# The same pieces of work in a new order on five engines

### Which function is being tuned?

```python
q = rope((xn @ Wq + bq).reshape(B, T, 16, 8)); k = rope(xn @ Wk + bk); v = xn @ Wv + bv   # xn = layernorm(x)
att = softmax(causal(einsum('bthd,bThd->bhtT', q, k) / sqrt(8)))
x = x + layernorm(einsum('bhtT,bThd->bthd', att, v).reshape(B, T, 128) @ Wo + bo)
xf = layernorm(x)
combine = top 2 of softmax(xf @ router_w), as weights per token and expert
routed = sum over e of combine[e] * (silu(xf @ w1[e]) @ w2[e])
shared = sigmoid(xf @ shared_gate_w) * ((silu(xf @ gate) * (xf @ up)) @ shared_down)
out = x + layernorm(routed + shared)
```

### Which lines change?

The strings of letters are replaced on all five engines (and SP). Each string has the same letters as before, so that each engine has the same pieces, and within a stream the order is kept; what changes is how the streams are merged. Cut to the first and the last lines of each engine (each cut line stands for lines that differ in the same manner; a Y at the front of VectorE's string is a piece without an instruction):

```diff
     "PE": """
-        AKAAKAKAAMKMMTMMMMTMAMSKMSAMVAMSKMSMSVTMSMVMAMKMMSMSMSMVSMMSVMSTMAVMAMKMMSSMSVMTSMSVMAMSAMSVMSAMSVMS
...
-        HMSVMSTMHSMVMSYYMSVMSYHMSVMSYHMSVMSYOMSYHSVMSVHMSYYMYHSYYYMSVHMYOSVTYOSYHSYVSYYVOSHSDSVDSDHSVSHSVDSQ
-        EESVHSYYEWOWSWVSHYSVYYSHYSVHSYYOVOYHYYYYYYYODDDHHHYYHHHDQEEYYHYYYHEYHWHYWYWHY""",
+        AKAAKAAKAMMKMTMMMMTMAMKMSAMSAMSVKMSMVTMSMSMMVMAMSMSMKSMMSMSVTMVMASMAMVMSMKSMSVMSTMVMSAMSAMSVMSASMVMS
...
+        HMSVMSTYSMHMSVMSYMVSMYHSMVMSYHSMVSMOSMYHSYVVMSHMYYYYMSHYSMVSHYMOSVTSOHYSYYYSYYVOSHSVDSDVDSHSVSHSVDSQ
+        ESHESYYVSEWOSVWHSYYWHSYYSHYSOOYHVVVYODYYDYDYHHYYYHYYHHHDQEHEYYHEYHWHYWHYYYWYY""",
     "ACT": """
-        AAAAAKAAAAAAAKAAAAAAASSVSKASASSAAAVAASSSSSSVKASASSAASAASASSSSVASASSSSSAAASASSAVSSSASASSSSSOOOOSSSVSO
-        OOOSOSSOAHSAASASSSSOSSHSSVHSSHSSHSSSSHSSSSHSSSSHSVSSVSSSHSHVSSSSSKSVSYSYYYSOOOOSASSOOOOSKSOSOVSHSSSO
...
+        AAAAAAAKAAAAAAAKAAAAASSSVKASASSAAAAVASSSSSSVSAKSASSAAAASASSSSVSASSASSSSAASAASAVSSSASASSSSOOSOOSSSOOS
+        OVOSOSSSOSSSHSSOSSHSSVHSSHSSSAHSSHSSSSSSHSASSHSVSSVSSSAHSVSSSASSKSYYYSVSYOSOOOSHASSOOOSOKSOSOSVSSHSO
...
     "DVE": """
-        CCAACCYYYYYYYYYKAAAAKAAAMMAMMMTMMMMMMMMTMMMMMKMMAMMAMMAMMMMATMMMMMMMMMMMMMMMMMMMMMMKMTMMMAMMAMMMMAMM
...
+        YCAACCCKAAAAAKAAMAMMMMMTMMYMMYMMMTMMMMMKMYAMYMAMAMMMMMATYMMMMMMMYMMMMMMMMMMMMMKMMMTMMAMMMAYMMMAMMMA
...
     "POOL": """
-        CAKKAAAAKKAAATATKKAAAATKKTAAAATAAAATAOAAOOTOATTYYYTYYYTYYTKKYTOYOYOKKOTYYYYYOTOYOOYYYTTYYYYTYYTYYTYY
...
+        CAKAAAAKKAAAKATTKAKAATATAKKAAATAAAATAAOAOOTOTYYYTAYYYTTYYKTYKOYOKTOOKYTYYYYOYTOYOOYYYTYYTYYYYTYTTOYT
...
     "SP": """
-        LLLLLCNNLALRRATRTRVLATVRLTVATLRVAOTLOVONTRVOOTVTTTRVTOVROVAOTVYNRVOTOOVOOTRVNOOTTVYTTRTVVOOVOTVNAVTR
...
+        LLLLLALCRRTLTARTALLNRVTTVVVROATOORVLTVOOTTNRTNVVTOVVOTORVLATRVROTOVOAOOTNOVOTTVRTTVOOOTVYVTRTYVANOVO
...
```

More of the change, by code:

```diff
@@ L143 @@
-        EESVHSYYEWOWSWVSHYSVYYSHYSVHSYYOVOYHYYYYYYYODDDHHHYYHHHDQEEYYHYYYHEYHWHYWYWHY""",
-    "ACT": """
-        AAAAAKAAAAAAAKAAAAAAASSVSKASASSAAAVAASSSSSSVKASASSAASAASASSSSVASASSSSSAAASASSAVSSSASASSSSSOOOOSSSVSO
-        OOOSOSSOAHSAASASSSSOSSHSSVHSSHSSHSSSSHSSSSHSSSSHSVSSVSSSHSHVSSSSSKSVSYSYYYSOOOOSASSOOOOSKSOSOVSHSSSO
[L147 to L150, removed]
@@ L151 @@
-    "DVE": """
-        CCAACCYYYYYYYYYKAAAAKAAAMMAMMMTMMMMMMMMTMMMMMKMMAMMAMMAMMMMATMMMMMMMMMMMMMMMMMMMMMMKMTMMMAMMAMMMMAMM
[L153 to L161, removed]
+        AKAAKAAKAMMKMTMMMMTMAMKMSAMSAMSVKMSMVTMSMSMMVMAMSMSMKSMMSMSVTMVMASMAMVMSMKSMSVMSTMVMSAMSAMSVMSASMVMS
@@ new lines @@
+        MSVSMSMSMVSMTSMVSMVMSAMVMSAMSAMSVMSMOSMVMSMSMSMMSVMSTSVMSVMVMMSMSMOMSMSOMSHSMVSVSVSMVSMOSMVSMHMSVMST
+        MMVMTMHMYYMSYYTSMHSMVMSYHSMVMSYYMSHMSVMSVMSTYYSMVSMHMSVMSYYMSVMSHMSVMSTYYSMVMSKYMSVMSHMSYVMSHMSYMSYY
+        SMVTSMKSMOVSVMSKSMMVMSASMASVMSMKSMOMSOVSVSHMSVVMSTOSMVMSHMSVMSHMSVMSHMSVMSHMSVMSYYMSYMSMVMSOMSVTYYYH
+        MSMYHSMYMSYVVMSYMSVMOSMYOMSHYSYVSVMYSMSMVOSMHMMYHMVTSMYYYMSTHMSVMSMVMHMYSMYTSMHSMYYMSVMSVMSHMSVMSYYM
+        STVMSHMSVMSHMSVMSYYMSVMSTYMSVMSMHSMVMSHSMVMSYMSVMSTMSVMSHMSVMSOYMVSMKYYSMHSVMYSMSMYSAMSYKVMSYYMSTVMS
@@ new lines @@
+        OMSOMSVHSVMSSVSMVMSVMSOMSHVSMHSMVMSHMSVMSHMSYMYSVMTVMSYHMYYMHYMYYSMOYYSMHSMVSMVMSHYMYYYYMSYHSMVSMASM
+        YOYSTVOSMKSVMSHVSVOSHMSVMSTMSVMSAMSVTMSYHMSVMSAMSVMSYMHMSVMSYTMSVMSKYMSVMSHMSVMSYMYSMVMTSMYYSMVMSHMS
+        VMSHMSVMSHMSYVMSYTMSVMSHMSVMSYOYMSVMSHSMYSMYVMSMSMYMSVVMSYYSMTVMSYMSOSMOHMSVMSVSVMSSMVSMOMSVMSHMSVMS
+        HMSVMSTYSMHMSVMSYMVSMYHSMVMSYHSMVSMOSMYHSYVVMSHMYYYYMSHYSMVSHYMOSVTSOHYSYYYSYYVOSHSVDSDVDSHSVSHSVDSQ
+        ESHESYYVSEWOSVWHSYYWHSYYSHYSOOYHVVVYODYYDYDYHHYYYHYYHHHDQEHEYYHEYHWYHWHYYYWYY""",
@@ new lines @@
+    "ACT": """
+        AAAAAAAKAAAAAAAKAAAAASSSVKASASSAAAAVASSSSSSVSAKSASSAAAASASSSSVSASSASSSSAASAASAVSSSASASSSSOOSOOSSSOOS
+        OVOSOSSSOSSSHSSOSSHSSVHSSHSSSAHSSHSSSSSSHSASSHSVSSVSSSAHSVSSSASSKSYYYSVSYOSOOOSHASSOOOSOKSOSOSVSSHSO
+        SSHSSHSVSHSSHSSSSSSHSOOOOSSVSHOOSOOOSSOSSSHSOHSHSSSHSYYYYVHSSSSHSSHSSSSHSSHSSSSSVSHSVSHSSSVSSSHSSVSS
+        SSOSOOOSSASKSOOOOSOHSASOVSYYSYSYHSSSOSHVSHSSHSSASHASSHHSASSAHSOOOOVHSSSSOOAOOSOSSHOSYYYSHYSOSHSSSVSS
+        SHSSSSAHSASSSKSSHSSSVSSVSHSSHSVSHSSSSHSSVSSSSOOHSOOSSVSSSOOOOSOSYYOYSYSSSHSSVOSSHSSHSSSHSSSHSVSHSSSS
+        HOOOOHSSHSSOHOOOOSSOHSSOSHSVYYSDYYSHSSHSDSQESHESSESHSOOHSSHOOOOSHHVODHHHHHYYDYQYHEHEEHHYHY""",
@@ new lines @@
+    "DVE": """
+        YCAACCCKAAAAAKAAMAMMMMMTMMYMMYMMMTMMMMMKMYMAMYMAMAMMMMMATYMMMMMMMYMMMMMMMMMMMMMKMMMTMMAMMMAYMMMAMMMA
+        MMMMMTMMMMMAMMMMAMMMAMMMMMMMYAMMMTMMMMOMMMMMMMAMMAMMMMMMOMMOMOMMMMMMMMMAMTOMOMMMMMMMMMMMMMMMMOMMOMMM
+        HMMMMMMMMHMMMTMMMMMTMMMMHMAMTMMMMMHMMMMMHMMMMMMHMMTMMMMMMMMMHMMMMMHMMTMMMMMKMMMOMMMHMMHMMMMYMMTMYMYM
+        OYOOMMKMMMMMMOOMMAMYMMMMMMMOMOMHMTMMMMMYMMHMMMMHMMMYMHMMMMYMOMHMMMMMMYMMMOOTMMOMHMMMMYMMOMOMMMHMMMMM
+        OMMOYMMMMHMMMMMHMMHMMMTMMYMMTMYMMHYMMMMMMHMMTMMMMMYMYMMHMMMMYMMYHMMTMMMYMHMMMMMMMMYHMMMMTMMMMMMHMMMM
+        MOMMHMMMMMTMMMMHMMMOMMMKOMYYMOMMMMHMMMAMMOMOMMYTMMMMMOYMOMMMMYYYMMHMYMAMMAHMMMMYHMMMMHMMYMMMMHMMMTMY
+        OMYMHYMMMHMMMMOOMOMMMMHMMMHMMOMOMMHMMMMMYTYYOMOKHMMMMHMMTMYMYMMMAMMYTMMYMHMMMAMMMYMMMMMHMMMMTYMMMMMY
+        MMMHMMMMMMMMMMMTMMMMHMMMMYHMMMOHMMMMMMTMMMMHMMOMMOMMMOMMHMMMMMMMMMOMMOMMTMMYMYMYMOMMMMMOMMYMMYHMMMMM
+        MMHMMMYMMHMTMMMMMMMOMHMMMMHMMMMHMMOOMYOMHYMMMYMHOMMOHMYMHMMMTYOOHYYHDDDHDYDHYDQOQEEHEWYOOOYHWWHOOHOO
+        HWDWDYDYHHYDYYDHYHDYHHYYYQYQHYEHEEYHYWHYWHYWWYYW""",
@@ L162 @@
     "POOL": """
-        CAKKAAAAKKAAATATKKAAAATKKTAAAATAAAATAOAAOOTOATTYYYTYYYTYYTKKYTOYOYOKKOTYYYYYOTOYOOYYYTTYYYYTYYTYYTYY
-        TOKKOYOAAOATYYAYYYYTYOYYOYOOYTYKKYTTYYYAAAYTYTYYYTOOYOTOYYTYYYYOYYOYOYOYTYYDDYYYYOYOWOYOYYDYDYYYYYYY
-        YYYYWYY""",
+        CAKAAAAKKAAAKATTKAKAATATAKKAAATAAAATAAOAOOTOTYYYTAYYYTTYYKTYKOYOKTOOKYTYYYYOYTOYOOYYYTYYTYYYYTYTTOYT
+        YYOKKYOAOAYTAYAYYYTYYOYOYOYOYTYYKTTYYAAYATYKTYYYTYOOYOOTYYTYYYYYOOYOYOYTYYYDDYYYOOYOYOYYWYDYDYYYYYYW
+        YYYYYYY""",
     "SP": """
-        LLLLLCNNLALRRATRTRVLATVRLTVATLRVAOTLOVONTRVOOTVTTTRVTOVROVAOTVYNRVOTOOVOOTRVNOOTTVYTTRTVVOOVOTVNAVTR
@@ L168 @@
-        RYOOOVOOTVNTYOOTVTARTRVVTOVOOTVNNNVTYVOOOTOOVTOOOYOOWOOYWY""",
+        LLLLLALCRRTLTARTALLNRVTTVVVROATOORVLTVOOTTNRTNVVTOVVOTORVLATRVROTOVOAOOTNOVOTTVRTTVOOOTVYVTRTYVANOVO
+        OOTOYRNVVTROOVATRTNRTVOVTOVVOTYVTOONVONTYOVONTOOOYOOWOOWYY""",
 }
```

### What did one profiled run look like?

How to read it: one execution, slowest core, us unless ns; L and a number is a source line. 1 busy time by engine, 2 the same in 40 slices (tenths; PEclk the granted TensorE clock), 3 DMA queues, 4 the chain that set the end, 5 groups by cost and what they waited for, 6 DMA issues and landing times. The chain is left out here.

```text
span 738.3 us, 13142 instructions
## 1 busy us (share of the span) xinstructions
PE 628.8 (85%) x4474; PEld 255.9 (35%) x4474; DVE 556.0 (75%) x1321; ACT 427.0 (58%) x593; POOL 254.4 (34%) x441
## 2 busy tenths in 40 slices
PE   3478778768999899898999989998999789989874
PEld 1232222212343332433333422542334224425453
DVE  3176778876877877688888968878888888758465
ACT  1225357565466667474666668377766776675421
POOL 2344133230432420533332432552522315525221
PEclk9968889988999989999999979999999999999968
DMA  7212102110301213112101034004110041040020
GB/s 218 67 54 65 41 28 78 36 42 1 136 2 48 67 55 131 37 41 98 53 22 48 19 66 168 18 20 149 46 50 23 20 132 54 1 153 10 5 79 12
DMA packets 48662, 44.17 MB, mean 60 GB/s; under 512 B 9957, under 2 KB 45267, under 8 KB 47571
## 3 DMA queue, kind: packets, MB, share of 16 engines
q1 hardware_dynamic: 48595, 43.33, 19.4%
HBM read 35.01 MB, written 7.84 MB: 58 GB/s over the span
## 5 line engine op out<-in xcount | busy, mean ns | idle before, releaser
L1148 DVE TENSOR_REDUCE nmx<-psM 128x1 f32<-128x512 f32 (+3 forms) x608 | 372.5, 657 | 79.9 <-PE psM L881 62.4
L749 ACT ACTIVATE pT<-psS 128x1024 f32<-128x1024 f32 x288 | 294.5, 1023 | 168.6 <-PE psS L906 167.0
L917 PE MATMUL psO<-pT,vx 128*32 128x512 f32 x1152 | 158.2, 624 | 1.5 <-ACT pT L749 1.4
L906 PE MATMUL psS<-QT,KT 64*128 64x512 bf16 x576 | 115.0, 396 | 21.8 <-ACT pT L749 17.1
L881 PE MATMUL psM<-KT,QT 56*128 56x512 bf16 (+3 forms) x768 | 119.4, 342 | 11.9 <-DVE nmx L1148 11.9
L666 POOL TENSOR_TENSOR hb<-hb,cb 128x512 f32<-128x512 f32 x63 | 79.3, 1269 | 128.2 <-DVEq L1251 104.6
L877 PE MATMUL psM<-tri,identb 64*128 64x128 bf16 (+2 forms) x704 | 61.4, 255 | 20.7 <-DVE nmx L1148 20.3
L962 PE MATMUL psY<-w,hb 128*128 128x128 f32 x480 | 75.4, 293 | 0.5 <-POOL hb L666 0.5
L957 PE MATMUL psX<-x2T,w 128*128 128x512 f32 (+1 forms) x128 | 71.1, 639 | 5.1 <-DVE hb L1242 3.4
L962 PEld LDWEIGHTS psY<-w,hb 128*128 128x128 f32 x480 | 62.2, 195 | 24.8 <-issue 23.2
L812 ACT ACTIVATE hb<-psX 128x512 f32<-128x512 f32 (+1 forms) x72 | 41.0, 570 | 46.2 <-PE psX L957 43.9
(11 more groups left out here) (194 smaller groups left out, 579.7 us busy)
## 6 DMA issues: line engine op xcount, KB each, us to landing
cb<-c_scr SPq DMA_DIRECT2D x7, 2304.0 KB, 10.1
QT<-q_scr SPq DMA_DIRECT2D x192, 32.0 KB
q_scr<-qp SPq DMA_DIRECT2D x8, 384.0 KB, 2.4
QT<-nmp SPq DMA_DIRECT2D x192, 2.0 KB
o_scr<-osb SPq DMA_DIRECT2D x120, 18.0 KB
xt<-x SPq DMA_DIRECT2D x8, 256.0 KB, 2.8
xr<-x SPq DMA_DIRECT2D x7, 256.0 KB, 2.8
oT<-o_scr SPq DMA_DIRECT2D x7, 256.0 KB, 3.5
```

The source lines that it names most:

```text
L749: nc.scalar.activation(pT[:, n % SLOTS, :, QS * r:QS * (r + 1)], psS[:, :, :].rearrange("p k (h t) -> p (k h) t", t=QS), ACT.Exp, scale=fl ...
L906: m = mm(out[k], KT[side(k), b % 2, P * kt:P * (kt + 1)], QT[side(k), :, t0:t0 + QS], start=kt < i, stop=True)
L917: m = mm(psO[32 * r:32 * (r + 1), :], vx[:, b % 2, kt, :], pT[:, n % SLOTS, HR * r:HR * (r + 1), :], start=(kt == 0), stop=(kt == i))
L1148: v.tensor_reduce(cut[:, HS * k + heads[0]:HS * k + heads[-1] + 1], max_bank(b, n)[:, 0:len(heads) * (hi - lo)].rearrange("p (h k) -> p h ...
```

### How fast was the old version?

| | |
|---|---|
| time, median of 3 runs | 732.99 us (732.63 to 735.13) |
| the profiled execution | 740.04 us, span 738.3 us |
| TensorE busy | 628.8 us (85%) |
| VectorE busy | 556.0 us (75%) |
| ScalarE busy | 427.0 us (58%) |
| GpSimd busy | 254.4 us (34%) |
| TensorE busy in 0 to 60 us | 7.5 + 9.9 + 15.1 of 3 x 20 us |
| TensorE busy in 200 to 600 us | 91.2, 93.7, 94.4 and 91.6 of 100 us each |
| TensorE busy in 700 to 739 us | 14.7 of 20 and 8.8 of 19 us |

### What was predicted before the run?

TensorE was taken to set the pace in the middle, chains of dependent small pieces at both ends. The sum was made of gaps: 733 + 6 - 5 - 3 = 731 us, range 720 to 742.

### Did it help?

The kernel now needs 7.2% more time.

The kernel after takes 787.7 us (median of 4 runs, 784.6 to 790.9) against 734.1 us for the kernel before in the same comparison: a ratio of 1.072, 95% interval 1.064 to 1.080. It is slower by some 54 us, where 731 us were forecast. The profiled execution of before was in the slow state (740.0 us against some 733), so the two spans (782.0 and 738.3 us) lie closer together than the times, and a lag worked out against it comes out some 7 us too small by its end.

What follows compares the result with a forecast made beforehand.

Steps and rivals of the forecast that it cites:

- The start: First units: a_split behind a_lo puts the second a_kT near 48 us and the first T near 49.5; +6 us.
- The middle: Between the ends: ScalarE's normalisation bursts, cut up, save a tenth to a fifth of TensorE's 42.5 us weight-load waits; -5 us.
- The end: Scratch tile's chain: last values under the routing chain, output pieces in the f chain's gaps, last hidden piece earlier; -3 us.

### Why was the prediction wrong?

The forecast was 731 us, in three terms: 6 us lost at the start, 5 us won in the middle, 3 us won at the end. (With the middle at nothing its terms add up to 736 us, where it says about 737.)

**The main cause.** TensorE, busy 85% of the span before, is held by pieces that GpSimd and SP run for it, and the new order put these behind other pieces that were waiting for something else. Two kinds of move account for some 70% of the loss. On GpSimd, a_split (it splits the keys of a unit of 512 tokens into parts; 1.5 us of work, in the last of eight units with its inputs there for 37 us) was put behind a_lo (the last step of the queries), T (the turned maxima) and o_w (the experts' hidden layers times their routing weights), so that TensorE's transpose of the keys, a_kT, found it missing: with a_split directly behind the step that makes its input again (a_rope, in six units) the kernel took 768.3 us instead of 787.7. On SP, evacuations (stores of a finished tile) and turned maxima were put between o_inv and o_dT (the store of the inverse softmax sums and the load that brings them back for the projection), so that o_dT went out up to 10.9 us behind o_inv instead of 2.0: with these four letters back alone it took 766.5 us. With both back it took 748.6 us, so that the two losses, 19 and 21 us, add up to the 39 measured together, of the 54 in all. That SP's string does this by itself was seen the other way round too: the kernel before with only SP's string exchanged took 756.4 us, against 731.4 us.

**The rest.** After both edits a loss of 2.3% stays (1.5 to 3.2%), and after one more move of a T on GpSimd 1.7% (744.9 us, 1.2 to 2.3%). In the trace some 9 us of this are waits in front of the first o_y (the experts' second layer) of three units. The chain from o_cT (TensorE's transpose of the routing weights) over two DMAs to o_w takes 14 to 15 us, and TensorE's own new order leaves only 10 to 13 us of other work in that stretch. This part was read from traces; no run put TensorE's pieces back alone, nor those of VectorE or ScalarE, so that their share is not shown.

**The start.** The step was that a_split behind a_lo delays the second a_kT to 48 us and the first T to 49.5, a loss of 6 us that nothing takes back. It was right in its steps too: a_lo ended at 46.1 us, 1.4 us later than before where about 1.5 were said, a_kT and T started at 47.7 and 49.2 us, ScalarE's first exponential was 8.8 us late, and the lag (how much later the same exponential starts than in the profile of before) was still 6.4 us at the 175th of 288. With a_split put back in the six units the first exponential was 2.6 us late.

**The middle.** This is the step that failed. It priced one kind of move, ScalarE's cut-up bursts, at 5 us off TensorE's waits for the exponentials, and put the other moves between the start and the end at nothing. The one that it priced can hardly be blamed: the weight loads' wait, on which it rested, went from 42.5 to 46.7 us, but the matmuls' own from 17.1 to 11.9 us. In all six kernels with the new strings of TensorE, VectorE and ScalarE this is 11.9 to 14.6 us, and with SP's new string alone 17.3. What it put at nothing is what cost the time: between the 181st and the 265th exponential the lag grew from 6 to 51 us. It did not ask of the later units what it had asked at the start. The letter of the last unit's a_split made the same move as those of the first two, and cost TensorE a wait of 8.2 us at 548 us. In SP's string the letters between o_inv and o_dT could be read as well. The price of a misplaced piece there is not its own duration but the wait of whatever stands in front of it: two evacuations are eight DMAs of some 0.3 us each, but they held o_dT for 10.9 us, since the second waits for ScalarE. Whether the middle won anything beside this stays open: with both kinds of move taken back the 175th exponential came 6.9 us ahead of that in the profile of before, which was itself some 7 us longer than usual.

The traces also show why such waits did not stay local: the chain runs in circles. At 548 us a_kT waits for GpSimd, GpSimd for a buffer that DMAs of SP have to free, SP for a_send (the store of the queries), and a_send for GpSimd's a_lo. While TensorE stands, the maxima and exponentials behind it stand too (VectorE was idle for 9.4 us there), and that time is lost to them, since in each engine's string nothing may overtake. The Trainium skill says the same of the structure, under "Trainium Architecture — The Big Picture", "Inside one NeuronCore": each engine has its own stream of instructions, and they meet only through semaphores. The trace agrees: a_kT's wait ends with the last step of a_split on GpSimd (L630), and in the 8.2 us no row of a matmul starts, although o_y and M behind a_kT follow within 1.5 us of it.

**The clock.** Part of the cost came behind the stalls. The matmuls of V (L917, eight of them) in the kernel after, just ahead of and behind the wait of 8.2 us:

```profile
546.58 1.06 PE L917 MATMUL psO<-pT,vx 128*32 128x512 f32 x8
559.11 1.93 PE L917 MATMUL psO<-pT,vx 128*32 128x512 f32 x8
```

The granted clock was 1.00 (2.4 GHz) from 536 to 548 us and 0.50 (1.2 GHz) from 553 to 562, after TensorE had stood idle, and the same eight matmuls took 1.93 us instead of 1.06. The mean granted clock of 500 to 600 us is 0.91, against 1.00 before. The Trainium skill has these two levels for a busy and an idle TensorE ("TensorE: Matmul & The Clock Gate", Part 1); this trace agrees. How much of the 54 us is the clock's stays open: over the whole span its mean is 0.938 against 0.941 in the profile of before, which has low stretches in other places, and TensorE was busy 9 us longer.

**The end.** The forecast of 3 us won, behind the start of the last scratch tile, came out in size: from the last matmul of its f_split to the end of the span it was 41.6 us before and is 38.3 us now. It is 38.3 to 38.9 us in all six kernels with the new strings of the computing engines, and 42.3 us with SP's new string alone; which of the moves made it was not separated. The granted clock is 0.85 there against 0.73 before, which the forecast did not speak of, so that the size may be partly luck. The lag fell more, from 51 us at the 265th exponential to 44 at the end, but TensorE is busy only 79 us behind that exponential instead of 86, so that a part of this is work that now stands ahead of it.

### What carries over to other kernels?

When the order of in-order engines changes, look first at the engines with most idle time, above all at the one that issues DMAs: for each piece that the busiest engine waits for, list what now stands ahead of it in its own queue and what that waits for, and price it by that wait, not by its duration. Do this over the whole span for every kind of move found once. Orders of several engines belong together; taking back SP's string whole cost 24 us here (769.3 against 744.9 us), while taking back four of its pieces won 21 (766.5 against 787.7 us).

### What did the runs show of the hardware?

SP is a resource that fills: one DMA issue took mostly 0.3 to 0.7 us of its time in these traces (the longest of 605 in the kernel before 2.9 us), and 24 loads of queries in a row 8.7 us, so that a small DMA behind them went out 7.4 us after its data were ready, although the DMA engines were busy only 25% of the time in that stretch (450 to 462 us of the kernel with SP's old order under the new ones).
